# Delta rule's inverse and roll sums on VectorE, value scaling on ScalarE, one-op own rows, another load order in grouped attention

**Profiler page.** One profiled execution on the slowest core, in us unless ns is written; L12 is line 12 of the kernel. 1 busy time (PEld: TensorE's weight loads), 2 busy tenths in 40 slices (PEclk: granted clock), 3 DMA queues, 4 the chain that ended last, 5 costly groups with the idle time before them and its releaser, 6 DMA issues. The chain is left out here.

```text
span 1140.9 us, 20039 instructions; the slowest of 8 cores (1123.2 to 1140.9 us)
## 1 busy us (share of the span) xinstructions
PE 893.2 (78%) x8115; PEld 501.5 (44%) x8115; DVE 713.2 (63%) x1440; ACT 440.1 (39%) x1112; POOL 274.7 (24%) x305
## 2 busy tenths in 40 slices
PE   4565647887957668298579999999997678888997
PEld 1111122323424458298323333333334466677775
DVE  4676657997765999854546766667664332533463
ACT  0000028750437430111145555555553143644464
POOL 0000010000022349400223533333222006643340
PEclk9999977998978876556689999999999667877787
DMA  9999900001017860000464000000000921133310
GB/s 269 332 330 338 321 18 0 0 1 45 1 43 197 228 166 1 1 3 1 176 131 160 2 2 2 2 3 2 2 2 2 313 114 45 46 118 118 138 55 3
DMA packets 21181, 106.41 MB, mean 93 GB/s; under 512 B 1985, under 2 KB 10593, under 8 KB 11361
## 3 DMA queue, kind: packets, MB, share of 16 engines
q1 hardware_dynamic: 21090, 105.14, 29.0%
HBM read 88.25 MB, written 0.10 MB: 77 GB/s over the span
## 5 line engine op out<-in xcount | busy, mean ns | idle before, releaser
L1585 PE MATMUL lstm_psG<-lstm_wi_less,lstm_xm 128*32 128x256 f32 (+1 forms) x2016 | 157.6, 386 | 7.7 <-DVE lstm_xm L1502 7.7
L1595 PE MATMUL lstm_psG<-lstm_w,lstm_hT 128*32 128x512 f32 x1008 | 134.2, 605 | 1.2 <-ACT lstm_hT L1439 0.8
L322 PE MATMUL emb_acc<-gene_ring 128*64 128x512 f32 x312 | 83.3, 661 | 62.7 <-DVE gene_ring L299 62.5
L299 DVE TENSOR_TENSOR gene_ring<-gene_ring 128x2048 f32<-128x2048 f32 x39 | 89.4, 2292 | 54.6 <-DMA gene_ring<-in_genes 54.6
L1585 PEld LDWEIGHTS lstm_psG<-lstm_wi_less,lstm_xm 128*32 128x32 f32 x2016 | 63.2, 111 | 84.8 <-issue 84.2
L1512 DVE TENSOR_TENSOR lstm_cell<-lstm_sig,lstm_cell 128x128 f32<-128x128 f32 x128 | 51.8, 405 | 55.4 <-ACT lstm_sig L1431 53.8
L1375 POOL TENSOR_TENSOR lstm_taken<-lstm_hrow,own 128x256 f32<-128x256 f32 x64 | 39.2, 613 | 191.8 <-DVE lstm_hrow L1524 180.0
L322 PEld LDWEIGHTS emb_acc<-gene_ring 128*64 128x64 f32 x312 | 20.5, 146 | 124.5 <-DVE gene_ring L299 98.5
L2655 PE MATMUL gh_psH<-group_w_ring,gh_zT 128*128 128x256 f32 x256 | 75.2, 446 | 0.0
L561 DVE TENSOR_TENSOR_SCAN mamba_state<-mamba_dA,mamba_du 128x1088 f32<-128x1088 f32 x32 | 74.3, 2399 | 0.1
L1431 ACT ACTIVATE lstm_sig<-lstm_psG 128x256 f32<-128x256 f32 x128 | 49.0, 383 | 59.5 <-PE lstm_psG L1595 51.2
(11 more groups left out here) (477 smaller groups left out, 1715.7 us busy)
## 6 DMA issues: line engine op xcount, KB each, us to landing
gene_ring<-in_genes SPq DMA_DIRECT2D x39, 1120.0 KB, 16.6
group_w_ring<-in_g_w SPq DMA_DIRECT2D x8, 2048.0 KB, 11.6
delta_y_rolled<-delta_y SPq DMA_DIRECT2D x16, 896.0 KB, 5.3
group_ring<-in_g_qkv SPq DMA_DIRECT2D x8, 1224.5 KB, 11.3
lstm_maskB<-lstm_mask_rows SPq DMA_DIRECT2D x4, 1024.0 KB, 19.7
lstm_w<-in_lstm SPq DMA_DIRECT2D x1, 2560.0 KB
lstm_w<-in_lstm SPq DMA_DIRECT2D x1, 2048.0 KB, 9.2
g_pre_w<-in_g_pre SPq DMA_DIRECT2D x1, 1405.0 KB, 14.2
```

What stands on the lines that cost most here:

```text
L299: nc.vector.tensor_tensor(w, w, m, ALU.mult).then_inc(s_masked, 1)
L322: ins = nc.tensor.matmul(acc[half * ROWS:(half + 1) * ROWS, q * HALF:(q + 1) * HALF], rows[:, EMB + P:EMB_ROW], rows[:, lo:lo + HALF], sta ...
L1585: ins = mm(psG[j * TRACK_ROWS:(j + 1) * TRACK_ROWS, bank, lo:hi], xm[:, parity, e * PICKS:(e + 1) * PICKS, :].rearrange("p k b -> p (k b)" ...
L1595: ins = mm(psG[j * TRACK_ROWS:(j + 1) * TRACK_ROWS, 2 * parity + g, :], hT[:, g, j * TRACK_ROWS:(j + 1) * TRACK_ROWS], w("wh")[:, e * GATE ...
```

**Old kernel.**

| what | value |
|---|---|
| time, median of 3 (lowest to highest) | 1147.08 us (1140.51 to 1183.22) |
| the profiled execution's own time, and its span | 1142.72 us, 1140.9 us |
| busy share PE, DVE, ACT, POOL | 78%, 63%, 39%, 24% |
| PE busy, 478.3 to 520.0 us (delta solve) | 41.70 of 41.70 us, granted clock 0.50 |
| PE busy, 600 to 700 us (LSTM) | 97.90 of 100.00 us, granted clock 1.00 |
| PE busy, 960 to 1141 us (grouped attention) | 161.18 of 181.00 us, granted clock 0.78 |
| DVE product of features L1912, 128x1024, mean | 1239 ns |
| POOL taken L1375, 128x256, mean, x64 | 613 ns |

**Task.**

```python
def _dpfp(x):
    x = jnp.concatenate([jax.nn.relu(x), jax.nn.relu(-x)], axis=-1)
    x = jnp.concatenate([x * jnp.roll(x, i, axis=-1) for i in range(1, N_ROLL + 1)], axis=-1)
    return x / x.sum(-1, keepdims=True)
...
    v_old = jnp.einsum('bhd,bhde->bhe', kt, W)
    delta = bt * (vt - v_old)
    W = W + jnp.einsum('bhd,bhe->bhde', kt, delta)
    out = jnp.einsum('bhd,bhde->bhe', qt, W)
...
    gates = xt @ Wi + h @ Wh + b                    # LSTM experts, one step
    i_, f_, g_, o_ = jnp.split(gates, 4, axis=-1)
    c = jax.nn.sigmoid(f_) * c + jax.nn.sigmoid(i_) * jnp.tanh(g_)
    h = jax.nn.sigmoid(o_) * jnp.tanh(c)
...
    att = jax.nn.softmax(qk, axis=-1)               # grouped attention, 8 groups of 16 heads
    z = jnp.einsum('bghsl,blgd->bsghd', att, vc).reshape(b, s, G * H * DV)
    h1 = jax.nn.silu(zn @ wz_w1 + wz_b1)
```

**Patch.** Delta rule: the roll sums (`sum_rolls`) and both parts of the inverse go to VectorE, one operation of full width for each part and half-step, the two parts in turn. The values are scaled by 64 operations of ScalarE, and TensorE waits for them head by head. On TensorE the matmuls of `first_of(k)` and `solve(k - 2)` alternate. LSTM: the own rows are kept by one `scalar_tensor_tensor` on VectorE, for step t - 1, behind group 0's row of step t; GpSimd's sums of own tiles no longer stand between steps. Grouped attention: the `w1` load of a group is issued behind the next group's load.

```diff
-                nc.gpsimd.tensor_tensor(
-                    taken[:, :, :], hrow[:, t % 2, :, :],
-                    c.own[:, TILES + t:TILES + t + 1].unsqueeze(2).broadcast_to([P, GROUPS, P]), ALU.mult
-                    ).then_inc(s["taken"], 1)
...
-                nc.gpsimd.tensor_tensor(rows, rows, taken[:, :, :], ALU.add).then_inc(s["own_rows"], 1)
...
+                v.scalar_tensor_tensor(rows, hrow[:, t % 2, :, :], c.own[:, TILES + t:TILES + t + 1], rows,
+                                       ALU.mult, ALU.add).then_inc(s["own_rows"], 1)
...
+                    if g == 0 and t >= 1:
+                        keep_own(t - 1)
...
-                t(ZQ[:, h, :].rearrange("p (b l) -> p b l", l=SEQ), z_of(h, 0), z_of(h, 1), ALU.add
-                  ).then_inc(s["zsum"], 1)
...
-                t(V[:, :, h, 0:DDIM], V[:, :, h, 0:DDIM], sumk[:, h, :].unsqueeze(2).broadcast_to([P, PAIRS, DDIM]),
-                  ALU.mult).then_inc(s["rhs"], 1)
...
-                    substitute(t, o, 0, rows, s["inverse_pool"])
...
+            for k in range(DHEADS):
+                h = head_at(k)
+                for j in range(PAIRS):
+                    ins = a(V[:, j, h, 0:DDIM], V[:, j, h, 0:DDIM], ACT.Copy, scale=sumk[:, h, j:j + 1])
+                ins.then_inc(s["rhs"], 1)
...
+            def sum_rolls(h):
+                dve.wait_ge(s["z"], (h + 1) * ZUNITS)
+                v.tensor_tensor(ZQ[:, h, :].rearrange("p (b l) -> p b l", l=SEQ), z_of(h, 0), z_of(h, 1), ALU.add
+                                ).then_inc(s["zsum"], 1)
...
             for h in range(DHEADS):
+                sum_rolls(h)
...
             for t in range(SIDE - 1):
...
+                shape = [P, SIDE - 1 - t, t + 1]
+                for n in range(PARTS):
+                    if t:
+                        dve.wait_ge(s["inverse"], 2 * PARTS * (t - 1) + PARTS + n + 1)
+                    v.tensor_tensor(step[:, n, 0:(SIDE - 1 - t) * (t + 1)].rearrange("p (t s) -> p t s", s=t + 1),
+                                    Ac[:, n, t + 1:, t:t + 1].broadcast_to(shape),
+                                    Xc[:, n, t:t + 1, 0:t + 1].broadcast_to(shape), ALU.mult
+                                    ).then_inc(s["inverse"], 1)
+                for n in range(PARTS):
+                    dve.wait_ge(s["inverse"], 2 * PARTS * t + n + 1)
+                    v.tensor_tensor(Xc[:, n, t + 1:, 0:t + 1], Xc[:, n, t + 1:, 0:t + 1],
+                                    step[:, n, 0:(SIDE - 1 - t) * (t + 1)].rearrange("p (t s) -> p t s", s=t + 1),
+                                    ALU.add).then_inc(s["inverse"], 1)
...
-            pe.wait_ge(s["rhs"], DHEADS)
             for k in range(DHEADS + 3):
...
+                for j in range(PAIRS):
+                    if k < DHEADS:
+                        first_of(k, j)
+                    if 0 <= k - 2 < DHEADS:
+                        solve(k - 2, j)
+                if 0 <= k - 1 < DHEADS:
+                    below_of(k - 1)
+                if k - 3 >= 0:
+                    output(k - 3)
...
+            for group in range(G_BUFS, GROUPS8):
+                next_group(group)
+                if group - 1 >= W1_BUFS:
+                    next_w1(group - 1)
+            next_w1(GROUPS8 - 1)
```

More of the change, by code:

```diff
@@ L1290, in lstm_experts @@
         pick = sb("pick", [P, GROUPS, STEP_TILE, MEMBERS * PLACES])
-        own_rows, taken = sb("own_rows", [P, STEP_TILE, GROUPS, P]), sb("taken", [P, GROUPS, P])
+        own_rows = sb("own_rows", [P, STEP_TILE, GROUPS, P])
         sig, cand = sb("sig", [P, GROUPS, 2 * P]), sb("cand", [P, GROUPS, P])
@@ L1305, in lstm_experts @@
                  "rest", "bothps", "bothT", "spread", "rps", "coef_own", "wi", "lessps", "less", "zero", "pick",
-                 "pickps", "hsel", "out", "ord", "own", "own_tile", "mine", "tail", "taken", "own_rows")
+                 "pickps", "hsel", "out", "ord", "own", "own_tile", "mine", "tail", "own_rows")
         s = {k: c.sem("lstm_" + k) for k in names}
@@ L1367, in _ @@
                 ).then_inc(s["pick"], 1)
[L1369 to L1374, removed]
-                nc.gpsimd.tensor_tensor(
-                    taken[:, :, :], hrow[:, t % 2, :, :],
-                    c.own[:, TILES + t:TILES + t + 1].unsqueeze(2).broadcast_to([P, GROUPS, P]), ALU.mult
-                    ).then_inc(s["taken"], 1)
-                pool.wait_ge(s["taken"], t + 1)
-                pool.wait_ge(s["own_rows"], t + 1)
-                rows = own_rows[:, t % STEP_TILE, :, :]
-                nc.gpsimd.tensor_tensor(rows, rows, taken[:, :, :], ALU.add).then_inc(s["own_rows"], 1)
-                pool.wait_ge(s["own_rows"], t + 2)
             def own_tile(i):
@@ L1397, in own_tile @@
                 pool.wait_ge(s["own_tile"], i + 1)
[L1399 to L1402, removed]
+            for i in range(TILES):
+                own_tile(i)
         @block.scalar
@@ L1497, in _ @@
             dve.wait_ge(s["near"], 16)
+            dve.wait_ge(s["own_rows"], 1)
             def masked_inputs(t, parity, g):
@@ L1506, in masked_inputs, with keep_own @@
                     ALU.mult).then_inc(xm_made[g], 1)
+            def keep_own(t):
+                dve.wait_ge(h_row[0], t + 1)
+                dve.wait_ge(h_row[1], t + 1)
+                if t >= STEP_TILE:
+                    dve.wait_ge(s["own_rows"], t - STEP_TILE + 2)
+                rows = own_rows[:, t % STEP_TILE, :, :]
+                v.scalar_tensor_tensor(rows, hrow[:, t % 2, :, :], c.own[:, TILES + t:TILES + t + 1], rows,
+                                       ALU.mult, ALU.add).then_inc(s["own_rows"], 1)
             def body(t, parity, first, last):
@@ L1520, in body @@
                     dve.wait_ge(cell_tanh[g], t + 1)
-                    if t >= 2 and g == 0:
-                        dve.wait_ge(s["taken"], t - 1)
                     v.tensor_tensor(hrow[:, parity, g, :], outg[:, g, :], cellt[:, g, :], ALU.mult).then_inc(h_row[g], 1)
+                    if g == 0 and t >= 1:
+                        keep_own(t - 1)
             for step in range(2):
@@ L1532, in _ @@
             steps(dve, body, rest)
+            keep_own(STEPS - 1)
             dve.wait_ge(s["pickps"], 1)
@@ L1656 @@
 PARTS = CHAINS // SIDE
-ROWS_AHEAD = 6
 PART_READY = DHEADS // PARTS
@@ L1715, in delta_attention @@
         Xc = sb("x_chains", [P, PARTS, SIDE, SIDE])
-        step = sb("step", [P, SIDE * SIDE // 4])
-        step_dve = sb("step_dve", [P, 2, SIDE * SIDE // 8 + SIDE // 2])
+        step = sb("step", [P, PARTS, SIDE * SIDE // 4])
         ZQ = sb("zq", [P, DHEADS, TOKENS])
@@ L1729, in delta_attention @@
         names = ("w", "kq", "x", "xps", "xT", "vps", "v", "bps", "beta", "yps", "y0", "z", "gs", "gsread",
-                 "sum", "rhs", "zeros", "eye", "biased", "zsum", "sums", "sumq", "diag", "ac", "inverse_pool", "inverse_dve", "dt", "wps",
-                 "first", "bps2", "below", "solved", "u", "ops", "o", "otps", "aps", "ord", "pool_ord")
+                 "sum", "rhs", "zeros", "eye", "biased", "zsum", "sums", "sumq", "diag", "ac", "inverse", "dt", "wps",
+                 "first", "bps2", "below", "solved", "u", "ops", "o", "otps", "aps", "ord")
         s = {k: c.sem("delta_" + k) for k in names}
@@ L1764, in of_part @@
             return a[:, n * heads:(n + 1) * heads, :, 0:SIDE].rearrange("p h j t -> p t (h j)")
[L1766 to L1777, removed]
         def read_out(eng, j, copy):
@@ L1813, in _ @@
               ).then_inc(s["biased"], 1)
[L1814 to L1821, removed]
-                t(ZQ[:, h, :].rearrange("p (b l) -> p b l", l=SEQ), z_of(h, 0), z_of(h, 1), ALU.add
-                  ).then_inc(s["zsum"], 1)
-                if h == 0:
-                    pool.wait_ge(s["v"], PAIRS)
-                pool.wait_ge(s["sum"], h + 1)
-                t(V[:, :, h, 0:DDIM], V[:, :, h, 0:DDIM], sumk[:, h, :].unsqueeze(2).broadcast_to([P, PAIRS, DDIM]),
-                  ALU.mult).then_inc(s["rhs"], 1)
[L1829 to L1833, removed]
-                    substitute(t, o, 0, rows, s["inverse_pool"])
-                    done = rows.stop
             n2.power(pool)
@@ L1915, in features, with z_of @@
                                         ).then_inc(s["z"], 1)
+            def z_of(h, roll):
+                return Z[:, h % 2, roll, :, SEQ:2 * SEQ]
+            def sum_rolls(h):
+                dve.wait_ge(s["z"], (h + 1) * ZUNITS)
+                v.tensor_tensor(ZQ[:, h, :].rearrange("p (b l) -> p b l", l=SEQ), z_of(h, 0), z_of(h, 1), ALU.add
+                                ).then_inc(s["zsum"], 1)
             def turn_blocks(n):
@@ L1948, in _ @@
             dve.wait_ge(s["ac"], PARTS)
[L1950 to L1957, removed]
-            for t in range(SIDE - 1):
[L1960 to L1975, removed]
@@ L1976, in _ @@
             dve.wait_ge(s["sums"], 1)
```

(43 more changed lines are left out.)

**Forecast.** Bounds: VectorE in the delta rule's heads and inverse, TensorE in solve and LSTM, late weight loads in the grouped attention. Its terms, stated as 24 to 26 us off the profiled 1143 us, gave 1118 us, from 1104 to 1134 us.

**Effect.** Change in run time: -4.1%.

The changed kernel takes 1096.73 us (median of 4 runs, 1089.13 to 1102.36) against 1144.16 us before (median of 4). The ratio is 0.9591, with a 95% interval from 0.9499 to 0.9683: 4.1% faster. The ratio is taken from the fast runs alone, as some runs of a kernel are a few per cent longer, with a lower clock on one die.

What follows compares the result with a forecast made beforehand.

Steps and rivals of the forecast that it cites:

- LSTM: the step that failed: LSTM steps: GpSimd stretches one product to 0.82 us each step, but TensorE idles only some 2%, so 4 us of 290.
- Solve: the step that failed: Delta rule's solve: the alternating products were priced at nothing, since TensorE is already full there.
- Inverse: Delta rule's inverse on VectorE: 124 operations, 21,824 numbers, at most 35 us, likely 33, from 38.6; 5 us gained.
- The slow side that was named: VectorE's inverse operations keep stretched durations without GpSimd; doubled work takes about 77 us, kernel near 1175 us; slower by over 2%: 0.03.
- Heads: Delta rule's heads: roll sum costs VectorE 1.2 us, gives back 2.1 plus 0.6; 1.5 us for five heads, 7 to 8.
- never rests: Delta rule's heads: VectorE never rests and GpSimd slows it, a 128x8 operation taking 2.30 us instead of 0.17.
- Grouped attention: Grouped attention: TensorE waits 7.7 us for group loads, which the new order issues earlier; 6 us counted.
- The end of the LSTM: End of the LSTM: 1 us gained, beside the 4 us in its steps.

**Why the prediction missed on the low side.**

The forecast was 1118 us (1104 to 1134); the kernel went from 1144.16 to 1096.73 us, ratio 0.9591. The terms of the forecast add up to 23 to 24 us, not to the 24 to 26 us that it states. The main causes are two. In the LSTM, GpSimd no longer reads memory beside VectorE: the 64 steps went from 287.1 to 269.7 us, and 16.0 of these 17.4 us came back when only such work was put back. In the delta rule's solve, TensorE runs two products in turn, which is worth 12.6 us (82.1 to 69.5 us), most of it because TensorE's granted clock then rises from 0.50 to 1.00 within the solve.

**LSTM: the step that failed.** The prediction saw that GpSimd stretches a product of VectorE to 0.82 us in every step, and then capped the gain at 4 us, "but TensorE idles only some 2% there". The stretch was read rightly, the cap was wrong: 97.90 us busy of 100 was taken for 98% of TensorE's peak. A step took 4.50 us and takes 4.22 us with the same matmuls at the same clock of 1.00. Over the 100 us from 600 us on, TensorE is shown busy for 97.90 us with 1417 matmuls before and for 100.00 us with 1515 matmuls after. The ends of matmuls are modelled in the profile, and the wait that a late row caused was in large part shown as busy: before, the row's products started 0.69 us after those ahead of them, of which 0.61 us counted as busy; now they start 0.43 us after them. The row that pointed to it is on the weight loads: they stood idle 35.8 us in 63 steps for group 0's row, and 0.9 us after the change. That idle time shows where the wait is, not how much can be gained, which was half of it. The Trainium skill, "Trainium Kernel Development and Optimization", Performance Expectations, calls matmul busy time a bad metric for the distance from the peak, since matmuls are pipelined; this trace agrees, with a gain of 17 us out of a stretch that looked full.

The cause was tested by itself. With two GpSimd operations a step put back on tiles of their own, for which nobody waits, the steps take 285.7 us again and the kernel 1112.07 us. With fills of like length, which read nothing, they take 271.2 us: a sum of VectorE inside a fill of 0.95 us takes 0.29 us, inside a GpSimd sum of 0.86 us it takes 0.70 us. The Trainium skill, "SBUF — State Buffer", Who interferes with whom, says that a VectorE instruction with two inputs in SBUF contends with a GpSimd instruction that reads SBUF, not with one that only writes it; both halves of that hold here, for these operations.

**Solve: the step that failed.** The prediction priced the alternating products "at nothing, since TensorE is already full there". Full meant 41.70 of 41.70 us busy at a clock of 0.50, and a TensorE that was shown busy all the time could still do more. With the old order put back alone the stage takes 82.3 us and the kernel 1105.19 us (ratio 0.9716, interval 0.9647 to 0.9785), so the order is the whole of the 12.6 us. It works in two ways. At a clock of 0.50 a round in which all four products of the solve run takes 5.06 us in turn and 6.36 us apart, but the first four rounds together take 1.7 us longer (16.42 against 14.74 us for the same 320 matmuls), since TensorE now waits for VectorE there. And the clock rises to 1.00 some 17 to 20 us after the inverse on every core. With the old order put back it stayed at 0.50 for 35 us or more on all eight, and in the kernel before for 42 us or more on seven and 29 us on one. From these rows I estimate 3.5 us for the first (1.3 us in each of the four full rounds that follow, less 1.7 us) and the rest, about 9 us, for the clock. That the clock can do it is shown: with the old order, but TensorE kept busy ahead of the solve, the stage took 62.9 to 66.8 us on the five cores whose clock stayed at 1.00, and 82 us on the two where it fell to 0.50. At 1.00 the order matters little: full rounds took 3.55 to 4.13 us apart on one core of that run, and 3.39 to 3.48 us in turn on one core of the changed kernel. Why the clock rises with the new order stays open. The order does not simply hold it up: with TensorE kept busy ahead of the solve and the new order, the clock fell from 1.00 on all eight cores, where the old order kept it on five.

**Inverse: right, a little small.** The doubled work of VectorE was put at 33 us and took 31.5 us, from 38.7 us. The term was sized from the durations of pairs, 0.11 us an operation beside the numbers; the starts show about 0.08 us, since one operation begins before the last has ended. The slow side that was named, stretched operations at twice the number, did not come: with GpSimd quiet none is stretched. The price given to it, a kernel of 1175 us, was also too high by the forecast's own terms: 38 us more for the inverse, with the other terms kept, gives about 1163 us.

**Heads: right in VectorE's work, partly by luck, and too large in time.** Counted were 7 to 8 us from the small operations that GpSimd no longer stretches, less the roll sums, in five heads. The roll sums of the other three heads, 1.2 us each, were left out, and so were other operations that got shorter, as the same small operation in the last head (0.96 to 0.17 us). VectorE's busy time fell by 7.45 us, from 76.98 to 69.53 us, but the stage by 3.2 us. The step that failed is that VectorE "never rests" there: beside the lead-in to the first head it waited 8.1 us in 5 places for the rolled copies, and now it arrives ahead of them more often and waits 13.6 us in 10. A copy takes 5.6 us to land (median), and ScalarE, which makes the next features, waited 16.7 us in 5 places for VectorE to read the last ones. By these waits it is that round of three, and not VectorE's work alone, that sets the pace; no run tested it.

**Grouped attention: right.** Issuing a group's load ahead of the previous group's output weights was put at 6 us; the stage got 5.2 us shorter, and with the old order of the loads put back it takes 186.1 us instead of 181.2. The end of the LSTM (1.0 us) came as forecast; the lead-in got 1.5 us longer, which wasn't counted and wasn't taken apart.

**What to carry to other kernels.**

A stretch where TensorE is "98% busy" can still give 6%: take the period of a step and the idle time of the weight loads, not the busy share, and ask what the clock was. Compare rounds that hold the same products, at the same clock. Small work on GpSimd that reads SBUF is not free beside VectorE operations with two inputs, wherever those are on the path of a recurrence; moving it to VectorE cost 0.48 us a step there and gained 0.28 us of the step. When an engine is relieved, look at what it will wait for next before the saving is booked.

**What the runs showed of the hardware.**

In the rows of the LSTM, a VectorE operation with two inputs that began while GpSimd's sum ran was held until that sum was over. Before the change the product that began at 702.65 us ended at 703.47 us, 0.15 us after GpSimd's sum; with the idle work put back, the sum of the cell that began at 695.02 us ended at 695.72 us, 0.14 us after GpSimd's. Operations that began just ahead of GpSimd's sum (at 702.44 and 694.71 us) took their usual 0.29 and 0.28 us, so a few hundredths of a microsecond decided which operation was held.

TensorE can be busy for 40 us on end and stay at a granted clock of 0.50 (41.70 us of 41.70 in the solve before the change, with most of its products on 32x32 and apart). With two such products in turn, and less busy time (13.40 us of the first 16.42), the clock rose to 1.00 on all eight cores. The same kernel can land on either side: with the products apart and TensorE busy ahead of the solve, the stage took 63 us on core 1, where the clock stayed at 1.00, and 82 us on core 7 of the same execution, where it fell to 0.50.
